# Weights of a mixture of experts split ahead of the first tiles, and the second mixture's residual rows stored from inside attention

## The edit

- First mixture: a raw chunk is loaded straight into the place of its low part, up to 8 in flight, and split in place. All 16 chunks are split before the first tile (0 to 4 on VectorE inside routing, 5 to 10 with TensorE and ScalarE, 11 to 15 on VectorE behind the list of rows), and no tile waits for its own expert. The residual store is issued behind all loads and row stores. Four tiles are written out in place of 16.
- The normalised rows have their own buffers: 3 in the first mixture, 8 in the second (in weight space not yet loaded).
- Both mixtures: the value mask, one broadcast compare on VectorE and 4 scalings on ScalarE a group, becomes 8 small operations on VectorE. The tables that only the tiles need are computed after the list of rows.
- Second mixture: 7 of 8 batches of the residual are stored from inside attention. The remaining experts are loaded one 512 KB part at a time, and 26 tiles, not 14, wait by a table value, with 28 written out.

```diff
-SPLIT_FIRST = 4
-GATED = 14
-WRITTEN_OUT = 16
+IN_FLIGHT = 8
+IN_EXP, IN_RANKS, BY_TENSOR = 1, 5, 11
+GATED = 26
+WRITTEN_OUT = 28
...
-        self.xf = [*(mem.staged if from_kept else ()), *mem.shared]
+        self.xf = [w[:, g * WE:(g + 1) * WE] for w in mem.xf_room for g in range(GROUPS // 2)] if from_kept else \
+            [x[:] for x in mem.xf_ring]
...
         def store_sums():
+            if self.from_kept:
+                sp.dma_start(there[:, NT - TB:NT, :], c.x[:, NT - TB:NT, :]).then_inc(self.sum_started, 16)
+                return
...
-                self.load_expert(sp, e)
+                for p in range(4):
+                    self.load_part(sp, e, p)
+            sp.wait_ge(self.kept_in, 64 * self.HELD_BACK)
+            sp.sem_inc(self.expert_in, self.HELD_BACK)
+            self.wait_rows(sp)
             store_sums()
-            for e in range(self.HELD_BACK, E + 2):
-                sp.wait_ge(self.kept_in[e % 2], 64 * (e // 2))
+            for e in range(self.HELD_BACK, E):
+                for p in range(4):
+                    self.load_part(sp, e, p)
+                    sp.wait_ge(self.kept_in, 64 * e + 16 * (p + 1))
                 sp.sem_inc(self.expert_in, 1)
-                if e < E:
-                    self.load_expert(sp, e)
         else:
             sp.wait_ge(c.x_rows[c.QUARTERS - 1], 16)
-            for n in range(STAGED):
+            for n in range(2 * E):
+                if n >= IN_FLIGHT:
+                    self.wait_raw(sp, n - IN_FLIGHT)
                 self.load_chunk(sp, n)
-            for n in range(STAGED, SPLIT_FIRST + STAGED):
-                sp.wait_ge(self.lo_in_psum, n - STAGED + 1)
-                self.load_chunk(sp, n)
+            self.wait_rows(sp)
             store_sums()
-            for n in range(SPLIT_FIRST + STAGED, 2 * E):
-                sp.wait_ge(self.lo_done, n - STAGED - SPLIT_FIRST + 2)
-                self.load_chunk(sp, n)
             self.keep_weights(sp)
...
-            sp.wait_ge(self.y_done, 3 * n + WRITTEN_OUT)
+            sp.wait_ge(self.y_done, 4 * n + 4)
...
-        act.activation(w[0][:, cut], m.staged[n % STAGED][:], ACT.Copy).then_inc(self.hi_done, 1)
+        act.activation(w[0][:, cut], w[1][:, cut].bitcast(F32), ACT.Copy).then_inc(self.hi_done, 1)
...
-            self.high_part(act, 0)
-            for n in range(SPLIT_FIRST):
-                if n + 1 < SPLIT_FIRST:
-                    self.high_part(act, n + 1)
-                normalise(n + 2)
+            for n in range(3):
+                self.high_part(act, n)
+            weigh()
+            for n in range(3, IN_RANKS + 2):
+                self.high_part(act, n)
+            groups = iter(range(GROUPS))
+            for n in range(IN_RANKS + 2, BY_TENSOR):
+                normalise(next(groups))
+                low_part(n - 2)
+                self.high_part(act, n)
+            for n in range(BY_TENSOR - 2, BY_TENSOR):
+                normalise(next(groups))
                 low_part(n)
-            for g in range(SPLIT_FIRST + 2, GROUPS):
+            for g in groups:
                 normalise(g)
+            for n in range(BY_TENSOR, 2 * E):
+                self.high_part(act, n)
...
-            act.activation(m.vals[g % HOT][:, at, :], m.at_slot[g % HOT][:, at, :], ACT.Copy,
-                           scale=self.c.token[:, t:t + 1]).then_inc(self.vals_ready, 1)
...
+        if not self.from_kept:
+            for n in range(IN_EXP, IN_RANKS):
+                self.low_part(dve, n)
         dve.wait_ge(self.ranked, 1)
...
-            if g % len(self.xf) >= len(self.xf) - HOT:
-                dve.wait_ge(self.xf_stored[g % len(self.xf)], 16 * (g // len(self.xf) + 1))
...
-            dve.tensor_tensor(m.at_slot[g % HOT], c.slot_iota[:, 0:NS].unsqueeze(1).to_broadcast([P, n, NS]),
-                              m.slot[:, at].unsqueeze(2).to_broadcast([P, n, NS]), ALU.is_equal)\
-               .then_inc(self.at_slot_ready, 1)
             dve.tensor_tensor(m.hot[g % HOT], c.slot_iota[:].unsqueeze(1).to_broadcast([P, n, P]),
                               m.lane[:, at].unsqueeze(2).to_broadcast([P, n, P]), ALU.is_equal)\
                .then_inc(self.hot_ready, 1)
+            for i in range(n):
+                t = HOT_T * g + i // TOPK
+                last = dve.tensor_scalar(m.vals[g % HOT][:, i, :], c.slot_iota[:, 0:NS], m.slot[:, n * g + i:n * g + i + 1],
+                                         c.token[:, t:t + 1], ALU.is_equal, ALU.mult)
+            last.then_inc(self.vals_ready, 1)
...
+        dve.sem_inc(self.tables_ready, 1)
+        if not self.from_kept:
+            for n in range(BY_TENSOR, 2 * E):
+                self.low_part(dve, n)
...
-                ready, last = (self.expert_in, E) if self.from_kept else (self.lo_done, 2 * E - SPLIT_FIRST + 1)
-                if isinstance(j, int) and j < GATED:
-                    pe.wait_ge(ready, pe.value_load(m.need[0:1, j:j + 1], min_val=1, max_val=last))
-                elif isinstance(j, int) and j == GATED:
-                    pe.wait_ge(ready, last)
+                if self.from_kept and isinstance(j, int) and j < GATED:
+                    pe.wait_ge(self.expert_in, pe.value_load(m.need[0:1, j:j + 1], min_val=1, max_val=E))
+                elif self.from_kept and isinstance(j, int) and j == GATED:
+                    pe.wait_ge(self.expert_in, E)
+                elif isinstance(j, int) and j == 0:
+                    self.wait_split(pe)
...
-            if not self.from_kept and isinstance(j, int) and j + 1 + SPLIT_FIRST < 2 * E:
-                self.high_part(act, j + 1 + SPLIT_FIRST)
...
+                elif kind == "out" and a == [-1, TB - 1, 1]:
+                    sp.wait_ge(self.bank_free, self.before(self.used, b) + (n + 1))
+                    sp.sem_inc(self.c.waited, 1)
+                    self.store_x(sp, b)
```

More of the change, by code:

```diff
@@ L196, in sb @@
             return ctx.enter_context(nc.sbuf_tensor(name, shape, dt))
+        outer = ctx
+        with ExitStack() as ctx:
+            sb("below_xf", [P, 2 * E * WE + E * WE // 2], F32)
+            low = sb("xf_in_w2_hi", [P, E * WE // 2], F32)
+            sb("between_xf", [P, E * WE // 2], F32)
+            self.xf_room = [low, sb("xf_in_w2_lo", [P, E * WE // 2], F32)]
+        ctx = outer
         self.w1 = [sb(f"w1_{x}", [P, E * WE], F32R) for x in ("hi", "lo")]
         self.w2 = [sb(f"w2_{x}", [P, E * WE], F32R) for x in ("hi", "lo")]
-        self.staged = [sb(f"staged{i}", [P, 1024], F32) for i in range(STAGED)]
         self.woff = sb("woff", [P, NS], I32)
@@ L218, in __init__ @@
             self.xt4 = [x[:].rearrange("p (k n) -> p k n", k=KC) for x in self.shared]
+            self.xf_ring = [sb(f"xf{i}", [P, WE], F32) for i in range(STAGED)]
             self.by_expert = [sb(f"by_expert{i}", [P, 2 * P], F32) for i in range(2)]
@@ L247, in __init__ @@
             self.wsel = sb("wsel", [P, NS], F32)
-            self.spare_need = sb("spare_need", [P, GATED], F32)
+            self.which = sb("which", [P, NS], F32)
             free = [x[:].bitcast(F16) for x in self.shared]
@@ L262 @@
 class Moe:
-    BEFORE_RANKS = 2
     KEPT = 2 * E
@@ L289, in __init__ @@
         if from_kept:
-            self.kept_in = two("kept_in")
+            self.kept_in = sem("kept_in")
             self.expert_in = sem("expert_in")
@@ L293, in __init__ @@
             self.kept_out = sem("kept_out")
-            self.staged_in = [sem(f"staged_in{i}") for i in range(STAGED)]
+            self.raw_in = [sem(f"raw_in{i}") for i in range(IN_FLIGHT)]
             self.hi_done = sem("hi_done")
@@ L306, in __init__ @@
         self.xf_ready = sem("xf_ready")
-        self.xf_stored = [sem(f"xf_stored{i}") for i in range(len(self.xf))]
+        self.xf_stored = [sem(f"xf_stored{i}") for i in range(1 if from_kept else STAGED)]
         self.fixed_done = sem("fixed_done")
@@ L324, in __init__ @@
         self.ids_ready = sem("ids_ready")
+        self.tables_ready = sem("tables_ready")
         self.landed_counted = sem("landed_counted")
@@ L359, in sync, with wait_rows, wait_raw, load_part @@
             for e in range(self.HELD_BACK):
-                self.load_expert(sp, e)
-            for g in range(GROUPS):
-                sp.wait_ge(self.xf_stored[g % len(self.xf)], 16 * (g // len(self.xf) + 1))
+                for p in range(4):
[3 more added lines that the diff above has]
+            self.wait_rows(sp)
             store_sums()
-            for e in range(self.HELD_BACK, E + 2):
-                sp.wait_ge(self.kept_in[e % 2], 64 * (e // 2))
+            for e in range(self.HELD_BACK, E):
+                for p in range(4):
+                    self.load_part(sp, e, p)
+                    sp.wait_ge(self.kept_in, 64 * e + 16 * (p + 1))
                 sp.sem_inc(self.expert_in, 1)
-                if e < E:
-                    self.load_expert(sp, e)
         else:
             sp.wait_ge(c.x_rows[c.QUARTERS - 1], 16)
```

(128 more changed lines are left out.)

10 lines of the change are left out of this document (2 added, 8 removed).

## The computation

```python
def _L0_ffn_ref(x, ln_gamma, ln_beta, gate_w, w1, w2):        # E = 8, K = 2, C = 256, F = 512
    xf = x.reshape(-1, Cc)
    rn = (xf - mu) * jax.lax.rsqrt(var + EPS) * ln_gamma + ln_beta
    logits = rn @ gate_w.T
    probs = jax.nn.softmax(logits, axis=-1)
    rw, sel = jax.lax.top_k(probs, K)
    comb = jnp.sum(jax.nn.one_hot(sel, E, dtype=xf.dtype) * rw[..., None], axis=1)
    h = jax.nn.gelu(jnp.einsum('nc,efc->enf', xf, w1), approximate=False)
    y = jnp.einsum('enf,ecf->enc', h, w2)
    out = jnp.einsum('enc,ne->nc', y, comb)
x = x + 0.5 * _L0_ffn_ref(_layernorm(x), ...)
x = x + _L0_attn_ref(_layernorm(x), ...)                      # 16 heads, causal, 512 tokens a batch
x = x + 0.5 * _L0_ffn_ref(_layernorm(x), ...)
```

## Baseline

| | |
|---|---|
| median of 3 runs | 1432.05 us (1431.02 to 1437.48) |
| the profiled execution | 1432.46 us, span 1430.7 us, granted clock 0.942 |
| first mixture | 0 to about 361 us, its first tile product at 87.03 us |
| attention | about 368 to 1092 us |
| second mixture | about 1093 us to the end, its first tile product at 1157.40 us |

### Profiler output for the unedited kernel

How to read it: one execution, slowest core, us unless ns; L and a number is a source line. 1 busy time by engine, 2 the same in 40 slices (tenths; PEclk the granted TensorE clock), 3 DMA queues, 4 the chain that set the end, 5 groups by cost and what they waited for, 6 DMA issues and landing times.

```text
span 1430.7 us, 30154 instructions
## 1 busy us (share of the span) xinstructions
PE 1226.0 (86%) x8722; PEld 995.0 (70%) x8723; DVE 884.6 (62%) x2273; ACT 740.7 (52%) x1892; POOL 682.5 (48%) x590
## 2 busy tenths in 40 slices
PE   5269999999469999999999999999978169999997
PEld 4147888888346777767676776767756157888887
DVE  6556444444438787777877777787775834444443
ACT  5554333333247666666666666666663633333332
POOL 4037666666124443434434343343443026777775
PEclk9679999999779999999999999999999579999999
DMA  6836566665471606143160614416003794444444
GB/s 211 264 89 143 134 155 158 167 173 101 124 170 55 139 6 162 26 107 84 44 147 0 158 32 95 96 39 137 1 1 134 223 392 80 74 75 73 73 74 60
DMA packets 99982, 160.01 MB, mean 112 GB/s; under 512 B 17808, under 2 KB 61584, under 8 KB 97872
## 3 DMA queue, kind: packets, MB, share of 16 engines
q1 hardware_dynamic: 55456, 112.24, 27.6%
q0 software_dynamic: 27264, 37.82, 16.0%
q10 hardware_dynamic: 17200, 9.18, 2.2%
HBM read 80.55 MB, written 78.66 MB: 111 GB/s over the span
## 4 chain that ended last, share of the span: by engine, by line
PE 62%; DVE 12%; ACT 9%; issue 8%; DMA 6%; SPq 1%; POOL 1%; ACTq 0%; POOLq 0%; DVEq 0%
PE psum L79 15%; PE psum L80 12%; PE psum L81 12%; PE psum L1502 7%; ACT p_rows L1306 6%; DVE negmax L1397 5%; PE psum L848 4%; PE psum L1514 4%; PE psum L1441 3%; DMA w_lo<-kept_w_lo 2%; PE psum L842 2%; PE psum L1449 2%; DVE p_rows L1330 1%; ACT xt_xf_hot L460 1%; DMA moe_xf<-xt_xf_hot 1%
## 5 line engine op out<-in xcount | busy, mean ns | idle before, releaser
L1330 POOL TENSOR_SCALAR p_rows<-p_rows,factor 128x128 f32<-128x128 f32 (+3 forms) x256 | 273.4, 1086 | 414.9 <-DVE factor L1406 414.9
L1306 ACT ACTIVATE p_rows<-psum,negmax 128x512 f32<-128x512 f32 (+3 forms) x512 | 263.3, 533 | 126.7 <-DVE negmax L1397 126.6
L872 ACT ACTIVATE h<-psum 128x512 f32<-128x512 f32 x142 | 84.8, 597 | 327.0 <-PE psum L81 327.0
L1397 DVE TENSOR_REDUCE negmax<-psum 128x1 f32<-128x512 f32 (+3 forms) x512 | 209.4, 482 | 51.1 <-PE psum L1449 51.1
L900 DVE TENSOR_TENSOR xt_lo<-psum,xt_hi 128x256 fp32r<-128x256 f32 x142 | 60.3, 425 | 252.0 <-ACT xt_hi L876 250.3
L527 POOL DMA_INDIRECT xg<-moe_xf,ids x142 | 141.8, 998 | 151.7 <-DVE ids L705 94.7
L1502 PE MATMUL psum<-ident,p_rows 128*128 128x128 f32 x1280 | 167.7, 280 | 26.3 <-ACT p_rows L1306 23.2
L1502 PEld LDWEIGHTS psum<-ident,p_rows 128*128 128x128 f32 x1280 | 149.0, 144 | 43.1 <-ACT p_rows L1306 22.7
L79 PE MATMUL psum<-w_hi,ht_lo 128*128 x568 | 171.9, 303 | 0.2
L80 PE MATMUL psum<-w_lo,ht_hi 128*128 x568 | 160.5, 283 | 0.0
L81 PE MATMUL psum<-w_hi,ht_hi 128*128 x568 | 160.2, 282 | 0.0
(11 more groups left out here) (187 smaller groups left out, 2610.9 us busy)
## 6 DMA issues: line engine op xcount, KB each, us to landing
q_rows<-q_rows_d SPq DMA_DIRECT2D x64, 192.0 KB, 5.0
k_rows<-k_rows_d SPq DMA_DIRECT2D x64, 192.0 KB, 5.6
q_rows_d<-xn_or_qk SPq DMA_DIRECT2D x45, 256.0 KB
staged<-in_w SPq DMA_DIRECT2D x16, 512.0 KB, 3.8
kept_w_hi<-w_hi SPq DMA_DIRECT2D x8, 1024.0 KB, 4.8
kept_w_lo<-w_lo SPq DMA_DIRECT2D x8, 1024.0 KB, 4.7
w_hi<-kept_w_hi SPq DMA_DIRECT2D x16, 512.0 KB, 8.4
w_lo<-kept_w_lo SPq DMA_DIRECT2D x16, 512.0 KB, 8.9
```

The costliest lines, as they stand in the source:

```text
L872: act.activation(m.h[p][:], hb[p][:], ACT.Gelu).then_inc(self.gelu_done, 1)
L1306: last = act.activation(m.rows_of(h)[:, IN_ROWS[i]:IN_ROWS[i] + (i + 1) * P], s[:, AT_QUERY[i]:AT_QUERY[i] + (i + 1) * P], ACT.Exp, bias=m ...
L1330: last = eng.tensor_scalar(m.rows_of(h)[:, cut], m.rows_of(h)[:, cut], m.factor[h % 2][:, i:i + 1], None, ALU.mult)
L1397: dve.tensor_reduce(m.negmax[:, i, h % GH:h % GH + 1], s[:, AT_QUERY[i]:AT_QUERY[i] + (i + 1) * P], AX.X, ALU.max, negate=True).then_inc(s ...
```

## Forecast, written ahead of the run

VectorE's masks were taken to bound each mixture from routing to the first tile, TensorE the tiles. First mixture -8 us, second +1, stores inside attention +0.5 summed to -7 us: 1425 us, 8 times in 10 between 1416 and 1434.

## Timing with the edit

The edit cost 0.84% of the run time.

The changed kernel took 1445.81 us (median of 6, 1444.25 to 1449.51) against 1434.53 us for the kernel before (median of 6): ratio 1.0084, 95% interval [1.0063, 1.0104]. It is slower by 0.84%, about 12 us. The forecast was 1425 us in a range of 1416 to 1434, so the sign was wrong and the time lies outside the range.

What follows compares the result with a forecast made beforehand.

Steps and rivals of the forecast that it cites:

- the price of the small mask operations: Both mixtures' masks: a group goes from about 1.9 to 2.3 us, so eight groups cost 3 to 4 us more.
- The wait that was to go: First mixture, before VectorE's first mask: 15.7 us idle for row stores out of shared buffers goes with separate buffers.
- a way to the other side: Strongest slower case: full 0.20 us operations (about +4 us a mixture), low parts delaying, stores delaying attention loads; 1437 us.
- "Some": First mixture, ahead of the third mask: an unsized part of 15.7 us returns as waiting for six chunks ScalarE drains.
- filled idle time: First mixture, before the first tile: an idle 2 us of VectorE at the exponentials is filled.
- -4 us were forecast: First mixture, routing to first tile: the first tile starts about 4 us earlier.
- The low parts that VectorE makes: First mixture, ahead of the first tile: 10 low parts of 1.22 us cost VectorE 12.2 us.
- Twelve more tiles that wait by a table value: Second mixture's tiles: twelve more gated tiles cost up to 2 us.
- The gain inside the first mixture's tiles: First dozen tiles: table waits and splitting go; 4 us counted of TensorE's 6.0 us without a releaser.
- Attention did not change: Attention: residual stores issued inside it were priced at +0.5 us.
- The second mixture's first gathered rows: Second mixture, behind the list of rows: they came 7 us behind it and come 2 us sooner with quiet DMA.
- The tables taken off the list: Second mixture, list of rows: the tables leave it, 2.3 us, against masks adding 3 to 4; about +1 us together.

## Review

### Why the prediction was wrong

The prediction was 7 us faster; the kernel became 12 us slower. The step that failed is the price of the small mask operations: 3 to 4 us a mixture in the sum, where VectorE took 8.0 us more in each. The wait that was to go returned for the most part, and one more term was mis-sized.

**The main cause: the eight small operations a group of masks.** The prediction took 0.14 us for each back to back, as an estimate, beside 0.20 us from start to end for a single one of 71 columns, and so 3 to 4 us more a mixture. They start 0.21 us apart: eight take 1.67 us, where one compare of 568 columns took 0.75 us of VectorE's time. With the compare, ScalarE made the scalings beside VectorE's next mask. A group went from 1.80 to 2.80 us. In the second mixture, the old masks put back alone brought the first Gelu 7.6 us sooner and took 0.47% (6.7 us) off the time. In the first mixture six of the eight groups stand on the path, 6.0 us. There the small operations, done twice, moved the first product by 10.3 us for 10 us of added work and the time by 0.93% (13 us, with 5 us either way). So by the traces the masks account for 7.6 + 6.0 = 13.6 us in the two mixtures, as much as the 13.5 us by which the profiled span grew, if in the first they could be taken away as they could be added; that direction was not run. The prediction named the full 0.20 us as a way to the other side, at about +4 us a mixture. By its own rows, 64 operations at 0.20 in place of 0.14 us are 3.8 us on top of the 3 to 4, nearly 8 us in all, which is what was measured: the right price was at hand, and the sum took the lower one.

The Trainium skill ("VectorE: DVE Perf Modes", section on the TRN2 errata) gives 58 cycles plus one per element (at no faster mode) from SBUF to SBUF, which makes an estimate of 134 ns for 71 elements at 0.96 GHz. The same section says that this row is too low for a single operation and that about 150 fixed cycles were measured on a large copy, an estimate of 230 ns here. The 209 ns measured here lie between the two: the measurement decides. Its advice on that place, that many small tiles pay a fixed cost each, agrees with this trace.

**The wait that was to go came back as another.** It was right that VectorE's 15.7 us wait for the row stores ended, and that some would return as a wait for the drained chunks, the low parts that ScalarE copies out of the accumulator. "Some" was 10.2 us of the 15.7, and the sum had set nothing down for it: -15.7 us for the wait, 12.2 for the low parts, 3 to 4 for the masks and -2 for filled idle time make only about -2 us, and -4 us were forecast. The wait began later, behind two groups of masks and five low parts, but it ended at 65.99 us, where it had ended at 65.54 us. What the change gained there was two groups of 1.80 us that no longer stood behind it, less than the 6.0 us that the other six lost. That the tables left the place ahead of the masks gained nothing in the first mixture, as they had stood ahead of the old wait. The six low parts leave the accumulator through ScalarE, each behind a group of rows of 2.1 us, and the one-hot matmuls, which write one of the banks that the low parts pass through, start only after the last, at 65.2 us. Drained ahead of the rows, the list came 9 us sooner and the time fell by 0.36% (5.2 us). Of the 9 us only 5.4 reached the first product. There the gather waits until 78.5 us, 2.8 us behind the list, and takes 7.7 us instead of 3.05 beside the residual stores.

**The low parts that VectorE makes** were priced at 12.2 us for ten. The five made within routing end before the new wait, which is longer than they are, and so cost nothing by the trace. The five behind the list of rows hold the first product by 3.1 us in the changed kernel, by the run that leaves them out; whether that reaches the whole time is open, as 3 us lie within its interval. With all terms together, the first product of the first mixture came 6.5 us later than before, where 4 us earlier was forecast.

**Twelve more tiles that wait by a table value** (gated tiles) were priced at up to 2 us. They cost 5.9 us: from tile 13 to tile 26 it took 52.3 us in place of 46.5. With six of them ungated, tiles 20 to 26 took 20.83 us in place of 24.24, 0.57 us for each of the six; the time fell by 0.24% (3.4 us), which agrees but is within the noise by itself. The prediction had the row for it: 6.0 us in 11 waits without a releaser in the first mixture, 0.55 us each, of which it counted 4 as gain where tables went and 2 as cost where they came. Every tile, gated or not, reads two other values from a table for the place of its weights, so a read as such does not set the gated tiles apart; whether the third read or the wait by its value costs the half microsecond, no run separates.

**The gain inside the first mixture's tiles** was smaller than forecast and was lost behind them. Tiles 0 to 14 took 1.4 us less (53.98 for 55.36) where 4 was forecast; without the first step, which ran at a lower granted clock in this execution, it is 2.6 us. Tiles 14 to 70 took 2.0 us more (213.4 for 211.4), and 212.6 to 213.9 us in every variant of the changed kernel. The 16 stores of the split weights now begin at tile 4 and not at 16; that they take the gain back was not tested.

**What was right.** Attention did not change (718.55 against 718.88 us), with the residual stored batch by batch. The second mixture's first gathered rows came 4.4 us behind the list and not 7.2: 2.8 us for 2 forecast; that the quieter DMA is the reason was not tested by itself. The tables taken off the list were counted as 2.3 us in the second mixture and are worth 3.2 us, as the run with the old masks shows. With the old masks in the second mixture, 20 gated tiles and the earlier drain together the kernel took 1431.14 us, 0.22% under the kernel before, interval 0.08 to 0.36%: without these three details the change gains, but less than the 0.5% forecast.

### What to carry to other kernels

Price a split of one wide operation into many narrow ones from start to start, by a row with the same operation back to back, or by its full duration where there is none. A saving on a helper engine that ran in the shadow is worth nothing, and work moved from it to the engine that binds costs in full. Before a wait is counted as gain, ask when it will end and not how long it was: here it shrank by 5.5 us and ended no sooner (65.99 against 65.54 us). When a wait is removed, look for the next engine that must be done by then (here the drain of the accumulator, then the row stores, then the gather) and take as gain only the distance to that one. A cost per instance seen in one stage is the best first price of the same construct in another (0.55 us there, 0.49 to 0.57 us here): multiply it, do not guess it again.

### What the runs showed of the hardware

- VectorE operations of 71 columns, without waits between them, start 0.21 us apart (bf16 to fp16, with two operands read per partition); a lone one takes 0.20 us (float32 to int32). There was no gain from issuing them back to back.
- A TensorE wait whose count is read from a table in SBUF lengthened a tile by 0.5 to 0.6 us, on average over 12 and over 6 tiles, though the last six came behind the last load that the count stands for (issued at 1231 us, the first of these tiles at 1249 us).
- 128 gathered rows took 7.7 us from issue to use beside 4 MB of stores in flight, and 3.05 us when the last of those stores had been issued 6 us before.
- From one execution to the next the granted clock rose from 0.50 to full some 3 or some 8 us behind a mixture's first product, and the first tile's step took 3.2 or 4.4 us with it.
